# A routed expert layer: rows written straight into regions of the experts, expert tiles loaded by SyncE instead of gathered

## The edit

The rows are no longer stored once and gathered for each tile. Each token's normed row is widened to 288 numbers (`ROW`): 256 features, its token number (`ID`) and its 16 weights (`ROUTE`). The scatters of the layer stage write this whole row, 1152 bytes, four times, once into the region of each chosen expert in `rows_dram` (a region has 4096 + 128 rows). The stores of `xm` go away. When the counts are known, SP writes 128 pad rows behind the rows of each of the 16 experts (`end_regions`), with the start of each read into a register of SP. SP then loads each expert tile as one contiguous block of 128 rows (`load_rows`), eight tiles ahead into eight buffers `xg`, with the block's start read into a register; the load of tile t waits for the add of tile t-8 to have landed. The fetch, the turn and the copies of the lists go away. VectorE takes a tile's weight out of the loaded row with two small instructions (`pick_w`, `sum_w`), and the adds take their row numbers from the loaded rows.

```diff
@@ SP
-            def store_xm(g, j):
-                at_least(sp, xm_done, (item(g, j) + 1) * H)
...
+            def end_regions(g, j):
+                if isinstance(g, int) and item(g, j) == ITEMS - 1:
+                    sp.wait_ge(zeros_stored, 48)
+                    sp.wait_ge(ends_known, 1)
+                    for n in range(EXPERTS):
+                        end = sp.value_load(end_rows[0:1, n:n + 1], min_val=0, max_val=EXPERTS * REGION - P)
+                        sp.dma_start(rows_dram[bass.ds(end, P), :], pad_rows[:]).then_inc(pads_in, 16)
+            def load_rows(t):
+                row = sp.value_load(tile_rows[t % P:t % P + 1, t // P:t // P + 1], min_val=0, max_val=EXPERTS * REGION)
+                sp.dma_start(xg[:, t % XG, :], rows_dram[bass.ds(row, P), :]).then_inc(rows_loaded[t % XG], 16)
+            def first_rows(g, j):
...
+                    sp.wait_ge(pads_in, 16 * EXPERTS)
+                    for t in range(XG):
+                        load_rows(t)
...
+            for t in range(XG, SLOT_TILES):
+                sp.wait_ge(added[t % G], ((t - XG) // G + 1) * 16)
+                load_rows(t)
@@ GpSimd
-                            recs_dram, bass.IndirectOffsetOnAxis(ap=rec[:, 0:1], axis=0),
-                            rec[:, 1:3].bitcast(F32), None).then_inc(recs_scattered[j % 2], 16)
+                            rows_dram, bass.IndirectOffsetOnAxis(ap=to_rows[:, j % 2, t, k:k + 1], axis=0),
+                            xm[:, j % 2, t, :], None).then_inc(rows_scattered[j % 2], 16)
...
-                pool.indirect_dma_start(xg[:, j % G, :], None, xm_dram,
-                                        bass.IndirectOffsetOnAxis(ap=slot_rows[:, t:t + 1], axis=0)
-                                        ).then_inc(gathered[j % G], 16)
...
-            pipeline(pool, D_TURNS, GD, [(gather, 0), (add_out, 6)], peel=D_TURNS)
+            pipeline(pool, D_TURNS, GD, [(add_out, 0)], peel=D_TURNS)
@@ VectorE
+            def pick_w(g, j):
+                t = g * GD + j
+                dve.wait_ge(rows_loaded[j % XG], (g * (GD // XG) + j // XG + 1) * 16)
+                dve.scalar_tensor_tensor(out=tile_w[:, j % G, :], in0=expert_no[:], scalar=tile_e[:, t:t + 1],
+                                         in1=xg[:, j % XG, ROUTE:ROUTE + EXPERTS], op0=ALU.is_equal, op1=ALU.mult
+                                         ).then_inc(w_picked, 1)
+            def sum_w(g, j):
...
-            pipeline(dve, D_TURNS, GD, [(hidden, GU_LAG), (weighed, DOWN_LAG)], peel=D_TURNS)
+            pipeline(dve, D_TURNS, GD, [(pick_w, GU_LAG), (hidden, GU_LAG), (sum_w, GU_LAG), (weighed, DOWN_LAG)], peel=D_TURNS)
```

More of the change, by code:

```diff
@@ L41 @@
 PAD_ROWS = P
+ROW = 288
+ID, ROUTE = DIM, DIM + 1
+REGION = TOKENS + P
+XG = 8
+assert ROUTE + EXPERTS <= ROW
 FS = 512
@@ L279, in build @@
         res3 = in_work_b.take([P, 2, H, DIM])
-        xm = in_work_b.take([P, 2, H, DIM])
+        xm = in_work_b.take([P, 2, H, ROW])
         xmT_s = in_work_b.take([P, 4, KD, H * P])
@@ L455, in build @@
         vec_chain_c = sem("vec_chain_c")
[L456 to L462, removed]
+        rows_made = sem("rows_made")
+        rows_scattered = [sem(f"rows_scattered{j}") for j in range(2)]
+        ends_known = sem("ends_known")
+        rows_known = sem("rows_known")
+        experts_known = sem("experts_known")
+        pads_in = sem("pads_in")
         w_copied = sem("w_copied")
         combined = sem("combined")
-        gathered = [sem(f"gathered{j}") for j in range(G)]
+        rows_loaded = [sem(f"rows_loaded{j}") for j in range(XG)]
+        w_picked = sem("w_picked")
+        w_known = sem("w_known")
         act_g_done = sem("act_g_done")
@@ L1637, in count @@
                 ins.then_inc(b_made["count"], 1)
-            def turn_recs(g, j):
-                if not (isinstance(g, int) and item(g, j) == ITEMS - 1):
-                    return
-                pe.wait_ge(slot_recs_in, 32)
-                b = open_bank(g, "count", j + 1)
-                for c in range(2):
-                    for what in range(2):
-                        at_ = (2 * what + c) * P
-                        ins = pe.transpose(ps[:, b, at_:at_ + P],
-                                           slot_recs[:, c, :].rearrange("p (x w) -> p w x", w=2)[:, what, :], ident[:])
-                ins.then_inc(slot_recs_turned, 1)
             b_stage = {"fc1": fc1, "xxT": turn("xxT", xx, xx_done), "gu": shared_gate_up, "o": o_out,
@@ L1656, in _ @@
             pe.wait_ge(c_consts, C_CONSTS)
-            def rows_read(g, j):
-                if isinstance(g, int) and item(g, j) == ITEMS - 1:
-                    pe.wait_ge(rows_done, 2)
             b_steps = []
             for name, lag in B_STEPS:
-                if name == "down":
-                    b_steps.append((turn_recs, 6))
                 b_steps.append((b_stage[name], lag))
-                if name == "down":
-                    b_steps.append((rows_read, 6))
             pipeline(pe, B_TURNS, B_PER, b_steps, peel=2)
```

192 lines of the change are left out of this document (83 added, 109 removed).

## The computation

```python
h = h + _L1_ffn_ref(_layernorm(h, axis=-1), router_w, bias, gate_w, up_w, down_w, sh_gate_w, sh_up_w, sh_down_w)

def _L1_ffn_ref(x, ...):                                     # x: 4096 tokens x 256
    topk_idx, tw = _route(x, router_w, bias)                 # 4 of 16 experts for each token, and their weights
    combine = (jax.nn.one_hot(topk_idx, E) * tw[..., None]).sum(1)
    y = silu(x @ gate_w[e]) * (x @ up_w[e]) @ down_w[e]      # for each expert e; 256 hidden features
    routed = sum over e of y[e] * combine[:, e]
    sh = silu(x @ sh_gate_w) * (x @ sh_up_w) @ sh_down_w     # shared experts, every token
    return routed + sh
```

## The kernel as it stood

| | before |
|---|---|
| time, median of 3 runs | 1519.62 us (1518.68 to 1520.7) |
| the profiled execution's own time | 1516.44 us |
| its span in the trace | 1514.7 us |
| TensorE busy | 1392.5 us (92%) |
| GpSimd busy | 835.6 us (55%) |
| VectorE busy, ScalarE busy | 752.7 us (50%), 636.5 us (42%) |
| granted TensorE clock, mean | 0.97 of 2.4 GHz |

### Profiler output for the unedited kernel

The page is one execution under the profiler, slowest core; times in us unless marked ns, Lnnn a source line. Parts: engine busy times, 40 slices in busy tenths (PEclk is TensorE's granted clock), DMA queues, the critical chain, the costliest instruction groups (busy, mean ns, idle before and its releaser), DMA issues.

```text
span 1514.7 us, 30232 instructions
## 1 busy us (share of the span) xinstructions
PE 1392.5 (92%) x10516; PEld 1207.5 (80%) x10516; DVE 752.7 (50%) x1928; ACT 636.5 (42%) x1314; POOL 835.6 (55%) x1049
## 2 busy tenths in 40 slices
PE   7999999975999999999999999889999998999990
PEld 6888888864778888888888887679988888888880
DVE  6777777741376755555555555732222222232220
ACT  1555655551323433332333332216555555555540
POOL 5444444412435644444555535337888888888872
PEclk9999999997999999999999999999999999999995
DMA  8532222206011111111111001514544545455448
GB/s 303 165 129 96 95 97 97 80 15 257 0 36 28 23 29 29 29 29 29 29 28 28 21 22 22 133 42 81 85 84 82 84 83 83 83 84 84 84 77 121
DMA packets 74940, 113.88 MB, mean 75 GB/s; under 512 B 15250, under 2 KB 59923, under 8 KB 74067
## 3 DMA queue, kind: packets, MB, share of 16 engines
q0 software_dynamic: 36000, 42.36, 17.0%
q1 hardware_dynamic: 34226, 65.99, 14.2%
q10 hardware_dynamic: 4608, 4.20, 0.8%
HBM read 75.80 MB, written 40.90 MB: 77 GB/s over the span
## 4 chain that ended last, share of the span: by engine, by line
PE 57%; DMA 28%; DVE 5%; issue 5%; POOL 3%; ACT 1%; SPq 0%; POOLq 0%; DVEq 0%; ACTq 0%
PE ps L1543 17%; PE ps L1550 16%; DMA odd_out<-o_w,slot_rows 13%; DMA out<-o_w,slot_rows 13%; PE ps L1429 5%; PE ps L1449 3%; PE ps L1496 2%; PE ps L1512 2%; PE ps L1460 2%; PE ps L1485 2%; PE ps L1592 2%; PE ps L1536 1%; PE ps L1473 1%; PE ps L1437 1%; DMA fc_w<-xm_dram,slot_rows 1%
## 5 line engine op out<-in xcount | busy, mean ns | idle before, releaser
L1688 PE MATMUL ps<-fc_w 128*128 128x128 f32 x2304 | 283.4, 277 | 0.3 <-ACT fc_w L994 0.3
L1688 PEld LDWEIGHTS ps<-fc_w 128*128 128x128 f32 x2304 | 271.1, 193 | 0.5 <-ACT fc_w L994 0.5
L1394 DVE TENSOR_TENSOR uv_w<-uv_w,ps 128x256 f32<-128x256 f32 x144 | 60.7, 422 | 315.6 <-ACT uv_w L1012 315.6
L840 POOL DMA_INDIRECT fc_w<-xm_dram,slot_rows x144 | 141.7, 984 | 60.9 <-issue 40.2
L1004 ACT ACTIVATE fc_w<-expert_gu 128x1024 f32 x144 | 152.2, 1057 | 40.0 <-issue 40.0
L810 POOL DMA_INDIRECT recs_dram<-recs x128 | 129.2, 1009 | 51.3 <-issue 44.1
L743 POOL TENSOR_TENSOR b_var<-b_mv,eps_col 128x2 f32<-128x2 f32 x48 | 9.7, 202 | 254.4 <-DVE b_mv L1146 254.2
L1705 PE MATMUL ps<-expert_d,uv_w 128*128 x576 | 149.1, 381 | 0.1
L854 POOL DMA_INDIRECT out<-o_w,slot_rows x72 | 114.3, 1588 | 26.2 <-issue 22.8
L854 POOL DMA_INDIRECT odd_out<-o_w,slot_rows x72 | 114.3, 1587 | 22.5 <-issue 21.3
L1550 PE MATMUL ps<-work,sh_gu 128*128 128x256 f32 x512 | 117.0, 388 | 4.7 <-DVE work L1223 4.7
(11 more groups left out here) (207 smaller groups left out, 2599.0 us busy)
## 6 DMA issues: line engine op xcount, KB each, us to landing
expert_gu<-in_x SPq DMA_DIRECT2D x32, 384.0 KB, 3.8
expert_gu<-in_xT SPq DMA_DIRECT2D x32, 384.0 KB, 3.0
h_dram<-work ACTq DMA_DIRECT2D x32, 128.0 KB, 1.7
work<-h_dram SPq DMA_DIRECT2D x32, 128.0 KB, 3.0
out<-work SPq DMA_DIRECT2D x32, 128.0 KB
xm_dram<-work SPq DMA_DIRECT2D x32, 128.0 KB
odd_out<-work SPq DMA_DIRECT2D x32, 128.0 KB, 2.4
expert_d<-in_expert_d SPq DMA_DIRECT2D x1, 4096.0 KB, 23.1
```

What stands on the lines that cost most here:

```text
L840: pool.indirect_dma_start(xg[:, j % G, :], None, xm_dram, bass.IndirectOffsetOnAxis(ap=slot_rows[:, t:t + 1], axis=0)).then_inc(gathered[j ...
L1394: dve.tensor_tensor(hT[:, j % G].rearrange("p k t -> p (k t)"), act_g[:, j % G, :], ps[:, b, FE:2 * FE], ALU.mult).then_inc(d_read["gu"], 1)
L1688: ins = pe.matmul(ps[:, b, c * P:(c + 1) * P], w_now[:, j % 2, k, c * P:(c + 1) * P], xgT[:, j % G, k, :], start=(k == 0), stop=(k == KD - 1))
```

## Forecast, written ahead of the run

GpSimd's issuing, 3.17 us a tile, was taken to bound the expert stage, TensorE the layer stage. Terms 37.6 + 3.0 + 0.75 = 41.4 us off 1519.62 gave 1478.2 us, range 1471 to 1484 (high end elsewhere 1490), chance 0.76.

## Measured

Faster: a run takes 2.9% less time than it did.

The changed kernel takes **1475.24 us** (median of 4 runs, 1474.90 to 1475.53), the kernel before, run beside it, 1519.15 us (1517.28 to 1520.70): a ratio of **0.9713, 95% interval 0.9701 to 0.9725**, some 43.9 us off. The profiled execution took 1475.53 us for a span of 1473.8, which is 40.9 less than the span before, 1514.7.

What follows compares the result with a forecast made beforehand.

Steps and rivals of the forecast that it cites:

- the pace, 3.153 to 2.87 us a tile: Expert stage: without gathers GpSimd keeps 1.89 us a tile, TensorE's 2.87 sets the pace; 37.6 us off over 133 tiles.
- the end, last turn to final sum: After the last tiles: GpSimd waits for VectorE's weighing, so the last add starts earlier; 3.2 less 0.2, 3.0 us off.
- no turn of the lists: Before the first tile: TensorE no longer turns the lists (L1648); 0.75 us off.
- my own sign of being wrong: Start of the expert stage: first turn expected near 1021.9; a first turn beyond 1025 would show the forecast wrong.
- the loads being late: Rival, late first tile: pads, scatters and loads crowd SP's queue and DMA engines; up to 10 us, 1478 to 1488; chance 0.10.
- The deadline: SP's queue before the first tile: 16 pads at 1.3 us each, then stores and load, hidden by some 10 us of cover.
- the loop of eight: Expert stage: a buffer's round from turn to next load landed takes 18.6 us, against 23.0 for eight tiles; costs nothing.
- The scatters: Layer stage: wider scatters take GpSimd 0.95 us each, at most 1.59, 5.1 us more an item; no time lost either way.
- the 20 us taken as cover: Layer stage: GpSimd has 20 us of each 39 us item free, taken to hide 5.1 us more of scatters.
- The transfers as the pace: Rival in the expert stage: transfers set the pace, so less issuing saves nothing; only 3.8 us gained, 1515.8 us; chance 0.04.
- the slower case: Rival in the expert stage: loads beside adds stretch the wait between adds two tiles apart; 46 us more, 1566; chance 0.04.
- two high ends, 1484 and 1490: Whole time: 1484 tops the forecast's range; 1490 takes in the late first tile and a loop just too short.

Runs made afterwards that it cites:

- the run with the extra gather: Changed kernel, with GpSimd issuing one more gather by index (128 rows of 8 bytes, never read) ahead of each add: 1524.77 us, ratio to before 1.005.
- the first run with six buffers: Changed kernel with six load buffers for eight, SyncE's wait left naming the add four back for two tiles of four: 1764.04 us.
- The second run with six: Changed kernel with six load buffers for eight, each load waiting for the add six tiles back: 1504.79 us, ratio to before 0.9911.
- the run with twelve: Changed kernel with every second scatter issued twice, the second into a tensor nothing reads, so 12 scatters an item for 8: 1480.85 us.
- the runs with six and five buffers: Changed kernel with six or five load buffers for eight, each load waiting for the add that many tiles back: 1504.79 us and 1676.57 us.

## Review

### Why the prediction was right, and where it missed

| step | predicted | measured |
|---|---|---|
| the pace, 3.153 to 2.87 us a tile | 37.6 | 37.5 |
| the end, last turn to final sum | 3.0 | 4.3 |
| no turn of the lists | 0.75 | 0.2 (layer stage to first turn) |
| the final sum | - | 1.4 |
| the start, up to the layer stage | - | -2.5 |
| sum, of the span | 41.4 | 40.9 |

*The pace* was right in mechanism and size, and it is shown, not only argued: the old issuing time alone, with 1 KB a tile, brings 3.193 us a tile back; eight buffers for the gathers don't remove it. In the run with the extra gather the tiles still come as whole blocks, and the gain is gone all the same; so that form alone does not bring it. What the form costs GpSimd is not separated: a contiguous load costs GpSimd 0.65 us in the flow where a gather cost 1.28, so form and issuing time go together there, and no run has a load of the old issuing time in the new form.

*The rule on issuing engines.* The row first: 0.50 of the DMA engines' time before, 0.57 after, in less time. The Trainium skill's page "DMA: Bandwidth & Descriptors", section "Issuing engines are not separate DMA queues", says that issuing DMAs from several engines at once saves only the time to initiate them, usually small beside the DMA itself. The trace agrees with the first half, and that saving was the 37.5 us; "usually small" does not hold here, where it was 1.28 of 3.17 us a tile. The Trainium skill's page "Perfetto Trace Analysis", section "DMA Optimizations", has the other side: where an engine is full of descriptor generation, spreading DMAs over the engines that can issue them may help. The trace of before agrees, with GpSimd busy for 339 of 419 us in such records and 0.30 us between them. That the loads went to a second engine was not what counted, though: all of them on GpSimd, at 2.54 us a tile with the add, kept TensorE's pace as well.

*The end* was the term that was sized wrong. The last add came 8.88 us behind the last turn, before 12.39, 3.5 earlier where I took 3.2 less 0.2; an add starts 0.83 us behind its weighing in the flow, not 1.0. And from the last add to the final sum it is 4.39 us, before 5.22, which I had left alone. The final sum itself, 27.9 us in place of 29.4, is 27.9 in the kernel before with eight gather buffers too, so this part is not shown to come from the change.

*The first turn* met my own sign of being wrong: 1025.05, where I had written 1021.9 and called anything beyond 1025 wrong. What I feared behind that, the loads being late, isn't it: the turn waits for nothing that SyncE brings, and there are 15 us of air. The first turns of the layer stage, before and after, are already 2.55 us apart:

```profile
359.17 1.09 PE L1536 MATMUL ps<-ident,expert_d 128*128 128x128 f32 x4 [11.81 <-DVE expert_d L1150]
```
```profile
361.72 1.08 PE L1534 MATMUL ps<-ident,expert_d 128*128 128x128 f32 x4 [11.68 <-DVE expert_d L1146]
```

In the other profiles this row stands anywhere from 357.54 (with the extra gather) to 361.63 (the first run with six buffers). The second run with six, which is the same up to there, has 359.37, so the place of this row does not go by the change. What sets it wasn't tested. The 0.75 us for the turn of the lists didn't show up: up to the first turn the layer stage got shorter by 0.16 us only.

*The deadline* was priced too dear (1.3 us a pad, measured 1.07; 10 us of cover, measured 15), *the loop of eight* about right (18.6 us; 18.1 by the run with six, 12.4 and twice 2.87), and eight buffers were needed: six cost 31 us. *The scatters* cost next to nothing at 0.96 us each, the lower end; my upper end, 5.1 us more an item called free, would have cost 7 us, as the run with twelve shows. The step that failed there is the 20 us taken as cover.

*The rivals.* The transfers as the pace and the slower case did not come: DMA share and adds rose together with the speed, and two tiles' adds stay 5.74 us apart. The median came 3.0 us under the 1478.2 given, about as much as the shown median of before lay above its profiled execution (3.2). The prediction names two high ends, 1484 and 1490; the result lies under both.

*Luck.* That the sum of the span came out within 0.5 us is in part luck. The end gave 1.3 us more than forecast and the final sum 1.4 that no term held; the lists gave 0.6 less, and the start took 2.5 that no term held.

### What to carry to other kernels

An engine that is busy for half of the span can still be the clock of one stage: look for the queue whose instructions follow one another with the same small gap while others wait for it, and count issue times of indirect DMAs like work. When the pace moves to an engine without any air, the loop behind it (buffers, landings, adds) needs air for its late loads, as the runs with six and five buffers suggest. And an engine's free time is cover only up to the next instruction in its queue that somebody waits for.

### What the runs showed of the hardware that was not expected

GpSimd's records of two DMAs can overlap: a contiguous load starts 1.0 us into an indirect add of 1.60 and both take 2.54 together, while a gather by index stood 0.30 us or more behind the end of the add (before, and in the run with the extra gather). After 6 us without work TensorE ran a tile's gate and up products in 3.62 us in place of 1.95, at its lower clock (0.50), and the next tile's at the upper one again (1.00). And the time up to the first turn of the layer stage ran from 357.54 to 361.72 us, 4 us apart, in profiles of kernels that hardly differ there.
